# Values product of attention with v stationary in four column strips and the probabilities moving

### What does this kernel compute?

```python
scores = (einsum('bihk,bjhk->bhij', qh_re, kt_re) + einsum('bihk,bjhk->bhij', qh_im, kt_im)) / math.sqrt(dh)
scores = jnp.where(tril, scores * jnp.exp(log_decay), -jnp.inf)
attn = softmax(scores, axis=-1)
vals, _ = jax.lax.top_k(attn, 50)
masked = attn * (attn >= vals[..., -1:])
attn = masked / jnp.maximum(masked.sum(-1, keepdims=True), 1e-09)
out = einsum('bhij,bjhd->bihd', attn, v)          # the product that the diff changes
x = x + out.reshape(B, N, D) @ Wo
...
```

### What does the change do?

For the first tile of a sequence the product stays as it was. From the second tile on, heads are taken in pairs, in the slot of the second one. Each product now has 32 columns of v as stationary operand (17 of the head and 15 that lie behind them) and a 128x128 block of probabilities as moving operand. Its result goes to one of four strips of 32 partitions of a ring bank: two heads, and even and odd key blocks apart. ScalarE copies the 128x128 result to `o_part`, and in the next slot one product with a constant 0/1 matrix `fold` adds even and odd, and turns the pair back into `ps_o`. `probs` gets a fourth buffer, `y1` moves into `qT1`, and the semaphore `folded` is new.

```diff
@@ -56,7 +56,7 @@
 NS = COPY_AHEAD + 1
 NR = 12
 NM = 5
-NP = 3
+NP = 4
 RING = 3
 DRING = 2
 SRING = 2
...
@@ -345,6 +344,12 @@
                 ins.then_inc(b_step, 1)
                 dve.wait_ge(b_step, b_steps)
 
+            b_link(nc.vector.memset(k["fold"][:, :, :], 0.0))
+            dve.wait_ge(consts, 16 + E_X + WINDOW + 4)
+            for j in range(P // PAD):
+                strip = slice(j * PAD, (j + 1) * PAD)
+                b_link(nc.vector.tensor_copy(k["fold"][strip, j // 2, :], k["ident"][strip, j * PAD:j * PAD + VE]))
+            dve.wait_ge(bias_in, 5 * PARTS * 16)
             b_link(nc.vector.tensor_tensor(b_raw[:, 0, :], b_raw[:, 0, :], b_raw[:, 1, :], ALU.add))
             for i in range(PARTS):
                 b_link(nc.vector.tensor_copy(b_part[:, :], b_raw[:, 0, :]))
...
@@ -421,6 +426,11 @@
     return [(c, min(CH, width - c)) for c in range(0, width, CH)]
 
 
+def second_of_pair(n):
+
+    return H <= n < HEADS and n % 2 == 1
+
+
 def ring_marks(own, older):
 
 
...
@@ -431,6 +441,8 @@
         if own and n % G == 0 and 0 <= n - G < HEADS:
             count += 1
             marks["max", n // G - 1] = count
+        if own and second_of_pair(n - PV_LAG):
+            count += 1
         if own and 0 <= n - LAG < HEADS:
             count += len(chunks(n - LAG))
             marks["turned", n - LAG] = count
...
@@ -498,7 +510,8 @@
         parts = scratch[:, 0:PARTS * D].bitcast(BF16).rearrange("p (s i h d) -> p s i h d", s=PARTS, i=2, d=DH)
         qT1 = sb("qT1", [P, NG, P])
         kT1 = sb("kT1", [P, NG, P])
-        y1 = sb("y1", [P, D])
+        y1 = qT1[:, 0:KD, :].rearrange("p c n -> p (c n)")
+        o_part = sb("o_part", [P, P])
         gate8 = sb("gate8", [P, 8])
         gate_r = sb("gate_r", [P, 8])
         gate_m = sb("gate_m", [P, 8])
...
@@ -684,21 +697,44 @@
                         nc.tensor.matmul(dbank()[0:1, 0:1], far[:, n % NR:n % NR + 1], k["one"][:, :], start=True, stop=True)\
                           .then_inc(s["dfilled"], 1)
 
-                    pv = [0]
-
-                    def values(n):
+                    pv, pair_item = [0], [0]
+
+                    def values_direct(n):
+
+                        pe.wait_ge(s["exped"], pv[0] + 1)
+                        if n == 0 and older:
+                            pe.wait_ge(s["o_ready"], 1)
+                        nc.tensor.matmul(ps_o[:, n, :], probs[:, pv[0] % NP, 0:P], k["v0"][:, 0, n, :], start=True, stop=True)\
+                          .then_inc(s["pv_done"], 1)
+                        pv[0] += 1
+
+                    def values_pair(n):
 
                         h, t = n % H, n // H
-                        pe.wait_ge(s["exped"], pv[0] + len(chunks(n)))
-                        if h == 0 and t + runs_before(0) > 0:
-                            pe.wait_ge(s["o_ready"], 2 * (t + runs_before(0)) - 1)
-                        for c0, cw in chunks(n):
+                        parts_of = chunks(n)
+                        ps = bank()
+                        for i, (c0, cw) in enumerate(parts_of):
+                            pe.wait_ge(s["exped"], pv[0] + len(parts_of) + i + 1)
                             for j in range(cw // P):
                                 kt = c0 // P + j
-                                last = nc.tensor.matmul(ps_o[:, h, :], probs[:, pv[0] % NP, j * P:(j + 1) * P],
-                                                        k["v0"][:, kt, h, :], start=(kt == 0), stop=(kt == t))
-                            last.then_inc(s["pv_done"], 1)
-                            pv[0] += 1
+                                for a in range(2):
+                                    strip = (2 * a + kt % 2) * PAD
+                                    col = (kt * H + h - 1 + a) * VE
+                                    last = nc.tensor.matmul(ps[strip:strip + PAD, 0:P], k["v0_flat"][:, col:col + PAD],
+                                                            probs[:, (pv[0] + a * len(parts_of) + i) % NP, j * P:(j + 1) * P],
+                                                            start=(kt < 2), stop=(kt + 2 > t))
+                        last.then_inc(s["filled"], 1)
+                        pv[0] += 2 * len(parts_of)
+                        pair_item[0] = items[0]
+
+                    def fold(n):
+
+                        h, t = n % H, n // H
+                        pe.wait_ge(s["emptied"], pair_item[0])
+                        if h == 1:
+                            pe.wait_ge(s["o_ready"], 2 * (t + runs_before(0)) - 1)
+                        nc.tensor.matmul(ps_o[:, h - 1:h + 1, :], o_part[:, :], k["fold"][:, :, :], start=True, stop=True)\
+                          .then_inc(s["folded"], 1)
 
                     att_item, experts = [0], [0]
 
...
@@ -816,8 +852,12 @@
                     for n in slots(own, older):
                         if own and n % G == 0 and 0 <= n - G < HEADS:
                             turn_max(n)
-                        if own and 0 <= n - PV_LAG < HEADS:
-                            values(n - PV_LAG)
+                        if own and second_of_pair(n - PV_LAG - 1):
+                            fold(n - PV_LAG - 1)
+                        if own and 0 <= n - PV_LAG < H:
+                            values_direct(n - PV_LAG)
+                        elif own and second_of_pair(n - PV_LAG):
+                            values_pair(n - PV_LAG)
                         if own and 0 <= n + S_AHEAD < HEADS:
                             score(n + S_AHEAD)
                         if own and 0 <= n - LAG < HEADS:
...
@@ -832,6 +872,8 @@
                             last(r, t)
                         for q, t in qstages_at(n, own):
                             q_last(q, t)
+                    if own:
+                        fold(HEADS - 1)
 
                 @block.scalar
                 def _(act):
...
@@ -892,7 +934,7 @@
                     def exps(n):
                         for c0, cw in chunks(n):
                             ps = full()
-                            if ex[0] >= NP:
+                            if NP <= ex[0] < H + NP:
                                 act.wait_ge(s["pv_done"], ex[0] - NP + 1)
                             nc.scalar.activation(probs[:, ex[0] % NP, 0:cw], ps[:, 0:cw], ACT.Exp, scale=1.0 / SCALE)\
                               .then_inc(s["exped"], 1)
...
@@ -954,6 +996,8 @@
                             h0 = n % H - G if n % H else H - G
                             copy(qT[MAX_ROW:MAX_ROW + 2, (n - G) // H % 2, h0:h0 + G, :],
                                  full()[MAX_ROW:MAX_ROW + 2, :].rearrange("p (a n) -> p a n", n=P))
+                        if own and second_of_pair(n - PV_LAG):
+                            copy(o_part[:, :], full()[:, 0:P])
                         if own and 0 <= n - LAG < HEADS:
                             exps(n - LAG)
                         for head, j in (counts_in(n, 1) if own else []):
...
@@ -1249,8 +1293,10 @@
 
                     def stage(r, t):
                         if r == 0:
-                            if t >= 0:
-                                dve.wait_ge(s["pv_done"], copied_upto((t + 1) * H - 1))
+                            if t == 0:
+                                dve.wait_ge(s["pv_done"], H)
+                            elif t > 0:
+                                dve.wait_ge(s["folded"], t * H // 2)
                             link(nc.vector.reciprocal(rden[:, :, :], ps_o[:, :, DH:VE]))
                             nc.vector.tensor_tensor(o_nat[:, :, :], ps_o[:, :, 0:DH], rden[:, :, :].broadcast_to([P, H, DH]), ALU.mult)\
                               .then_inc(s["o_ready"], 1)
...
@@ -1376,15 +1422,16 @@
 
             "neg_max": sb("neg_max", [P, 2, G, 2], BF16), "stack": sb("stack", [P, 2, H, NSLOT, DH], BF16),
             "q_nat1": sb("q_nat1", [P, H, PAD]), "k_nat1": sb("k_nat1", [P, H, PAD]),
-            "v0": sb("v0", [P, T, H, VE]), "v1": sb("v1", [P, H, VE]),
+            "v0_flat": sb("v0", [P, T * H * VE + PAD - VE]), "fold": sb("fold", [P, 2, VE]), "v1": sb("v1", [P, H, VE]),
 
             "state": sb("state", [P, NG, G, VE]),
         }
+        k["v0"] = k["v0_flat"][:, 0:T * H * VE].rearrange("p (t h e) -> p t h e", h=H, e=VE)
         experts_in = ctx.enter_context(nc.semaphore("experts_in"))
         setup_block(nc, w, k, experts_in)
         names = ["filled", "emptied", "dfilled", "drained", "sfilled", "copied", "moments_ready", "scale_ready", "normed",
                  "rope_ready", "parts_ready", "stacked", "form_ready", "guess_ready", "counted", "limit_set", "max_ready",
-                 "neg_ready", "drop_ready", "exped", "pv_done", "o_ready", "low_ready", "low_exped", "feat_sum", "feat_ready",
+                 "neg_ready", "drop_ready", "exped", "pv_done", "folded", "o_ready", "low_ready", "low_exped", "feat_sum", "feat_ready",
                  "x3_ready", "gated", "out_ready", "pool_step", "dve_step", "redo_step"]
```

(3 more changed lines are left out.)

### What does the profiler show before the change?

The page is one execution under the profiler, slowest core; times in us unless marked ns, Lnnn a source line. Parts: engine busy times, 40 slices in busy tenths (PEclk is TensorE's granted clock), DMA queues, the critical chain, the costliest instruction groups (busy, mean ns, idle before and its releaser), DMA issues. The chain is left out here.

```text
span 4473.0 us, 71395 instructions
## 1 busy us (share of the span) xinstructions
PE 3736.4 (84%) x22928; PEld 3069.4 (69%) x22928; DVE 3304.4 (74%) x8998; ACT 2454.3 (55%) x5244; POOL 1532.7 (34%) x3759
## 2 busy tenths in 40 slices
PE   2378998998678898999867888899976799989997
PEld 1267777777556777777755777778764677777886
DVE  5977778884587788888378777888828777888851
ACT  0256567664256666676225666666623566676642
POOL 2254334431244443332114444433212543344210
PEclk8567778667767777776666777667766677786677
DMA  3000000000000000000000000000000000000000
GB/s 104 1 1 4 4 4 4 1 2 5 3 4 1 4 4 4 4 3 1 5 3 4 4 4 3 2 4 2 2 6 3 1 4 4 4 4 1 2 2 3
DMA packets 23915, 24.87 MB, mean 6 GB/s; under 512 B 6278, under 2 KB 22679, under 8 KB 23450
## 3 DMA queue, kind: packets, MB, share of 16 engines
q1 hardware_dynamic: 13198, 12.11, 0.9%
q10 hardware_dynamic: 10252, 7.38, 0.6%
HBM read 15.30 MB, written 4.19 MB: 4 GB/s over the span
## 5 line engine op out<-in xcount | busy, mean ns | idle before, releaser
L698 PEld LDWEIGHTS ps_o<-v,probs 128*128 128x128 f32 x4608 | 770.4, 254 | 205.7 <-ACT probs L897 135.0
L698 PE MATMUL ps_o<-v,probs 128*128 128x17 f32 x4608 | 800.4, 312 | 132.2 <-ACT probs L897 110.0
L889 ACT ACTIVATE signs<-scores,limit 128x256 bf16<-128x256 f32 (+6 forms) x896 | 743.4, 830 | 265.0 <-POOL limit L1038 109.9
L897 ACT ACTIVATE probs<-ring 128x512 f32<-128x512 f32 (+3 forms) x768 | 373.4, 486 | 746.5 <-PE ring L677 712.4
L1216 DVE MAX8 tops<-rest 128x8 f32<-128x256 f32 (+6 forms) x896 | 741.9, 828 | 30.9
L1038 POOL TENSOR_SCALAR limit<-sums,step_size,limit 128x1 f32<-128x1 f32 x448 | 201.5, 450 | 1250.1 <-ACT signs L889 1250.1
L676 PE MATMUL ring<-qT,kT 128*128 128x128 bf16 x2304 | 430.6, 266 | 117.1 <-issue 109.9
L677 PE MATMUL ring<-identb,drop 128*128 128x128 bf16 x2304 | 434.7, 268 | 0.0
L1165 DVE TENSOR_SCALAR_CACHE_REDUCE scores<-sring 128x512 f32<-128x512 f32 (+3 forms) x768 | 401.1, 545 | 41.3 <-PE sring L650 38.1
L676 PEld LDWEIGHTS ring<-qT,kT 128*128 128x128 bf16 x2304 | 285.4, 124 | 181.2 <-issue 163.1
L889 ACT ACTIVATE signs<-scores,first_limit 128x256 bf16<-128x256 f32 (+6 forms) x448 | 371.1, 828 | 64.8 <-DVE scores L1165 14.8
(11 more groups left out here) (193 smaller groups left out, 7180.6 us busy)
## 6 DMA issues: line engine op xcount, KB each, us to landing
w<-in_W ACTq DMA_DIRECT2D x2, 2048.0 KB, 11.1
X<-in_x SPq DMA_DIRECT2D x32, 128.0 KB, 2.1
out<-X SPq DMA_DIRECT2D x32, 128.0 KB, 1.7
down_rows<-in_W_con ACTq DMA_DIRECT2D x1, 1024.0 KB, 5.7
up_rows<-in_W_expT SPq DMA_DIRECT2D x1, 1024.0 KB, 11.4
w_qkv<-in_WqkvT SPq DMA_DIRECT2D x1, 768.0 KB
down_tree<-in_down_tree ACTq DMA_DIRECT2D x1, 512.0 KB
up_tree<-in_up_tree SPq DMA_DIRECT2D x1, 512.0 KB
```

Source lines behind the costliest of these rows:

```text
L698: last = nc.tensor.matmul(ps_o[:, h, :], probs[:, pv[0] % NP, j * P:(j + 1) * P], k["v0"][:, kt, h, :], start=(kt == 0), stop=(kt == t))
L889: nc.scalar.activation(signs[:, 0:width], scores[:, n % NS, 0:width], ACT.Sign, bias=at, scale=-1.0, accum_out=sums[:, n % NR, j:j + 1]).t ...
L897: nc.scalar.activation(probs[:, ex[0] % NP, 0:cw], ps[:, 0:cw], ACT.Exp, scale=1.0 / SCALE)\
```

### What were the times without the change?

| | |
|---|---|
| median of 3 runs | 4473.59 us (4465.28 to 4477.45) |
| the profiled execution's own time | 4474.75 us |
| its span | 4473.0 us |
| TensorE products busy | 3736.4 us (84%), 22928 products |
| TensorE weight loads busy | 3069.4 us (69%) |
| VectorE busy | 3304.4 us (74%) |
| ScalarE busy | 2454.3 us (55%) |
| GpSimd busy | 1532.7 us (34%) |
| mean granted TensorE clock | 0.712 of full speed |

### What was expected?

TensorE and VectorE were taken to share the limit: 400 us off TensorE, folds adding 45, about 350 net, 60 to 65% returning as about 220, set-up 3 us or less; forecast 4250 us, 4080 to 4490 in 8 of 10 cases.

### What happened to the run time?

New time over old: 0.9819, so faster.

The new kernel takes 4388.60 us (median of 4, 4382.50 to 4395.34) against 4471.58 us before (median of 4): ratio 0.9819, 95% interval 0.9805 to 0.9833, 83 us less. The prediction named 4250 us.

What follows compares the result with a forecast made beforehand.

Steps and rivals of the forecast that it cites:

- The old product is bound by its weight load, 0.12 us, and the new one shares one product's time among four strips, 0.06 us, which takes 400 us off.: Values products on TensorE: four overlapping column strips share one product's time plus issue, about 0.06 us each, some 400 us off.
- The 224 folds add 45 us, and TensorE loses about 350 us net.: Products on TensorE that turn a pair back, each a full float32 load: about 45 us added, leaving about 350 us net.
- 60 to 65% of that comes back as time.: Kernel time: of TensorE's 350 us net loss, 60 to 65% returns, about 220 us, as much of VectorE's idling awaits TensorE.
- one pair of 60 us windows: Two halves of a tile's sixteen slots: TensorE busy 58.79 and VectorE 44.18 of 60 us, then 53.30 and 50.61.
- the 220 us forecast: Whole kernel: the time expected back from TensorE's net loss of about 350 us, about 220 us.
- The copies on ScalarE cost about 60 us of an engine that is busy 55%.: ScalarE: 224 copies of 128 columns add about 60 us to an engine busy 55% of the span.
- The fold at a tile's end, for which VectorE waits in the same slot, costs microseconds 28 times.: Tile ends: VectorE's wait for the fold costs some microseconds 28 times; part of the 4540 us slower case; slower 0.13.
- Strips might not overlap, 4540 us.: Values products: strips run one after another at 0.15 us; with the tile-end fold cost, about 4540 us; slower 0.13.

### Why was the prediction right in direction and too large?

The main cause of the outcome: the cheaper values product saved at least as much TensorE time as was forecast, and was worth about 170 us to the kernel, but half of that was given back at a new wait. The pair's result took one of three ring banks. At one place of every tile with more than four key blocks, TensorE wanted that bank for the expert products before ScalarE had copied it out, stood 2.6 to 3.0 us, and then did 16 expert products (32 rows of the profile, which shows each float32 product as two) in 9.7 us at a mean granted clock of 0.54, where the old kernel took 6.0 us at 1.0. VectorE waited behind them. With the result moved to free columns of another bank, and all else as in the change, the kernel took 4298.3 us, 90 us less; with the bank, copy and fold added to the old kernel, it took 4553.0 us, 83 us more, of which the same wait is a part (16 times 1.3 us) and the folds' 91 us of TensorE's time another.

- *The old product is bound by its weight load, 0.12 us, and the new one shares one product's time among four strips, 0.06 us, which takes 400 us off.* The mechanism was right, and the size too high. The figures are of the profile's rows, of which each float32 product has two. That the 17 moving columns were not what the old product cost shows in the kernel before: behind a full weight load, rows with 8, 17 or 128 moving columns all started 213 ns apart at the half clock (17 and 128 columns 112 ns at the full clock), and rows with 256 columns 427 ns. The new product took 29 ns a row at the full clock and 53 ns at the half clock, half of the forecast: four rows share 109 ns, where the forecast took 160 ns to share and added issue time. The values products lost 524 us (800.4 to 276.9). With only two strips in use from the third key block on, a row took 43 and 82 ns. The Trainium skill, "TensorEngine Tiling (Array Packing)", Performance Considerations, advises to swap stationary and streaming operands and tile the columns when the right-hand side is 32 wide or less; this case's traces agree, with the numbers above.
- *The 224 folds add 45 us, and TensorE loses about 350 us net.* The folds took 92.5 us, twice the forecast, since each is two rows. TensorE lost 395 us (3736.4 to 3341.1), slightly more than forecast; of the 524 us the folds took 92.5, and the expert products, at the lower clock, rose by 56 (380.0 to 435.9).
- *60 to 65% of that comes back as time.* This is the step that failed. 21% came back (83 of 395). Two things were missed. The first: even with no new structure the share is lower. With most old products left out TensorE lost 428 us and the kernel 162, or 38%; with the result out of the ring TensorE lost 490 us and the kernel 171, or 35%. In eight of a tile's sixteen slots (means of tiles 1 to 7) VectorE was busy 94 to 96% of the time already, so mostly the others could shrink, and at head 13, where it waits 4.8 us for the expert products, before and after, the values product is not what holds it. A share read from one pair of 60 us windows (TensorE 58.79, VectorE 44.18) overstated it, since such a window averages full slots with two or three that wait. The second: the new wait, 90 us, which takes the share from 35% to 21%. Against the 220 us forecast, the change without the wait (171 us) is 49 us short, and the wait takes it down by 88 more; in the share itself the first miss is the larger.
- *The copies on ScalarE cost about 60 us of an engine that is busy 55%.* The busy time was right (2454.3 to 2507.3, 53 us), and the conclusion wrong. What mattered was not how long the copy took (0.26 us) but when it came: behind two counts and a normalisation in ScalarE's order, while a three-bank ring waited for it. The Trainium skill, "TensorEngine Tiling (Array Packing)", PSUM Bottleneck, warns that the copy out of PSUM may become the limit once TensorE is faster; here that is so by the copy's place and not by its length.
- *The fold at a tile's end, for which VectorE waits in the same slot, costs microseconds 28 times.* It was named as the risk. VectorE's new wait for it is 0.56 us per tile, about 16 us in all, and is not the main cause.
- *Strips might not overlap, 4540 us.* They do: with two strips in place of four, one product followed every 109 ns at the full clock and not two.

The 83 us that were gained lie mostly where no selection runs: 63 us at the passages from one sequence to the next and at the end, 19 us in the heads. That 19 is the difference of shorter slots (heads 3, 7, 10 and 15) and longer ones (head 12 above all, and heads 5 and 6 by 0.70 and 0.51 us). The fourth buffer of `probs`, which came with the change, was not run by itself. The range, 4080 to 4490 us, held the time; 220 us forecast against 83 was the miss.

### What carries over to other kernels?

When a change adds an item to a ring of buffers, write down for each later user of the ring which item it now waits for, and where in the other engine's order that item is released: a copy of 0.26 us cost 90 us here. Time taken off an engine comes back only in the slots where another waits for it, so list the slots one by one; here 35% came back with the wait removed, and 38% with most old products left out. Where a wait makes TensorE stand, add the lower clock of the work behind it: of some 7 us that one place lost, about 3 were the wait and nearly 4 the clock.

### What was not expected of the hardware?

Column strips overlap: float32 products of 128 moving columns and 32 stationary ones came at the full clock one every 109 ns with two strips, and two with four. By our estimate from these two rates a product holds its strip for about 218 ns. The order of the products made no difference: with two neighbours in the same strip the distance by row stayed 30 ns against 29. The Trainium skill, "TensorE: Matmul & The Clock Gate", The mechanism, says that products start and end in program order; with that rule and 218 ns for each product in its strip, the sorted order should have been slower, by two products of one strip in a row. It was not, so the two together do not describe this kernel; the measurement decides. What lets the strips overlap in that order was not tried, and since the profile's ends are modelled, its rows cannot tell.

At one of the 16 places where TensorE waited, tile 5 of the second sequence, the clock held its full level through the wait of 2.6 us (1.00 in that stretch) and fell to the half level 1.8 us into the work behind it. Over all 16, with waits of 2.6 to 3.0 us, it fell 1.6 to 4.5 us after the wait began: in twelve within 2 us of the work behind it, in four (tile 4) before that work began. With waits of 0.9 to 1.5 us at the same place (the structure added to the old kernel) it fell in five of 16, and the expert products' mean clock was 0.87; with no wait, before the change or with the result out of the ring, it stayed at 1.0 in all 16.
